# A vision tower with a per-token feed-forward interleaved: the token timetable a quarter of a quarter round earlier, one TensorE job per slot

## The chip, the cores and the metric

The kernel runs on one core of one Trainium2 chip. The metric is the device time of one execution in microseconds (us), median of the runs shown. Engines are TensorE (PE; its weight loads PEld), VectorE (DVE), ScalarE (ACT), GpSimd (POOL) and SyncE (SP, which only issues DMAs and waits). Everything is float32.

## What is computed

The input is 64 images of 64x64 pixels with 3 channels. Cut to what matters:

```python
h = layer_norm(x @ fc0_w + fc0_b)                    # width 32
for i in range(4):                                   # the tower
    x1 = irfft2(mix(rfft2(h)[24 x 12 modes], w[i]))  # spectral convolution
    h = layer_norm(x1 + h @ conv_w[i].T + conv_b[i])
    if i < 3: h = gelu(h)
h = gelu(gelu(h @ fc1) @ fc2) @ fc3                  # one number a pixel: (64, 64, 64)
h = layernorm(h + relu_attention(h))                 # per image, 64 tokens of 64
h = layernorm(h + product_key_ffn(h))                # the costly token part
# product_key_ffn: 8 heads; two score matrices of 64 keys, the best 16 of each, the best 16
# of their 256 sums; gather 16 rows (key and value, 128 numbers) a head and token from a table
# of 32768 rows; weight and sum them; causal softmax attention over 64 tokens; project
```

## The kernel before, in words

**Two strands.** The tower works through 8 rounds (`GROUPS`), each of 8 images. The token part works on tiles of 128 tokens (2 images), 32 tiles in all, four for each round. The tokens of round g's images are worked on during round g+1, between the tower's instructions; those of the last round follow after the tower (the tail). Round 0 therefore has no token work, rounds 1 to 7 have it, and the tail has nothing else. Rounds 0 and 1 are written out, rounds 2 to 7 are one loop body, so all of these run the same order.

**The tower.** A round has five stages. Stages 0 to 3 are alike: 16 steps (pointwise product or convolution, square, sum, reciprocal root, transposes, the DFT along the width), 9 more slots in which that pipeline drains, and then the modes: `f3` (DFT along the height, 2 slots), `mix` (six chunks of 48 small matmuls, the mixing of the channels, 6 slots), `ts`, `hi` and `t3` (back-transforms, 5 slots). In the mixing chunks PE fills two banks, and ACT (line 572) and DVE (line 716) each evict one of them in four copies; `ts` (line 437) waits for all of them. The last stage has 26 slots: 16 steps, with the fully connected layers seven slots behind.

**Slots.** At the end of each of these 178 places a round, every engine calls `slot()`, which issues the token events of that slot, in the order of a list that all engines share (`ORDER_0`, `ORDER_1`, `ORDER_G` for rounds 2 to 7, `ORDER_T` for the tail, in which everything stands in slot 0). An event has a part on some engines and none on the others. So a late event on DVE also makes DVE's tower work of the next slot late.

**A tile's events.** `PRE`: fetch the tokens (`hin`, a DMA of SP), first attention and normalisation (`hT`, `qkv`, `att`, `ctx`, `res1`, `ln1`, `h1T`), scores (`qpk`, `sim0`, `sim1`), the two top-16 searches on DVE (`A...`, `B...`), `best`, `index`, the third search (`C...`), `sub` and nine pick operations (`pick0eq` to `pick2sum`) that yield the rows to gather. POOL then issues 128 indirect DMAs a tile (line 1083), 16 a head, into two buffers; head u needs the buffer that `sum` of head u-2 has freed. Four `scale` events a head on ACT (line 1193) wait for a quarter of the gather each; `fold` and `sum` on DVE (lines 1337, 1343, 1347) add the 16 rows. `POST`: the second attention (`h1Tq` to `res2`, with `expa`, eight exponentials on ACT, ahead of `pT0`), `ln2` and `store`. ACT evicts most jobs (line 1175); it must wait with `sim0` and `sim1` until DVE has finished the search before (line 1271).

**Jobs.** Twenty of a tile's events (`JOBS`) are matmul jobs of PE. All of them use one PSUM bank, so each job waits on PE until ACT or DVE has read the job before it (`pe.wait_ge(self.s_read, f)` in `pe_event`), and PE's tower work stands behind that wait. Lines of the jobs: `hT` 1109, `qkv` 1111 to 1113, `att` 1115, `ctx` 1117, `res1` 1119, `h1T` and `h1Tq` 1121, `qpk` 1124, `sim` 1129, `qT` 1133, `kT` 1137, `s0` and `s1` 1143, `pT` 1147, `o0` and `o1` 1151, `oT` 1155, `res2` 1158.

**The timetable.** `tile_events` gives each event a time in units of a quarter round (UNIT, one tile's share of a round). `timetable` turns the time into a slot, by `TIME` for the gathered rows' sums (an estimate of when each slot ends) and by `ROOM` for all others (a share of room that each slot is thought to have); a mixing slot has by far the most room, 3.5 against 1.0 or less for most.

## Time and profile before

| | us |
|---|---|
| median of three runs | 6834.09 |
| lowest and highest | 6821.73, 6841.02 |
| the profiled execution: time | 6840.01 |
| the profiled execution: span of its trace | 6838.2 |

| engine | busy us | share |
|---|---|---|
| PE matmul | 4902.8 | 72% |
| DVE | 4540.7 | 66% |
| POOL | 4131.8 | 60% |
| ACT | 4004.9 | 59% |

The span is what lies between the first and the last instruction of the trace; the execution's own time is 1.8 us longer. The chain that ended last is 39% PE, 22% DVE, 13% POOL, 13% issue and 10% ACT, so no engine holds the whole span: the shares are averages over rounds of one kind and a tail of another.

### The profile page before, as it was taken

What the parts mean: (1) busy time and instruction counts of PE and PEld (TensorE: products, weight loads), DVE (VectorE), ACT (ScalarE), POOL (GpSimd) and SP (SyncE); (2) the same over time, 40 slices, a digit from 0 to 9 for tenths busy, and PEclk for the clock granted to TensorE, in tenths of its full rate; (3) what the DMA queues carried; (4) which work ended last, traced back from release to release, by engine and by line L of the source; (5) the groups of instructions that cost most, each with busy time, mean ns of one, the idle gap of its engine ahead of it and who ended that gap; (6) DMA issues with size and microseconds to landing.
All of it is one profiled execution on the core that took longest, in us unless ns stands there. A gap on an engine that the chain in (4) does not pass through costs nothing.

```text
span 6838.2 us, 135984 instructions
## 1 busy us (share of the span) xinstructions
PE 4902.8 (72%) x44522; PEld 3841.9 (56%) x44522; DVE 4540.7 (66%) x14790; ACT 4004.9 (59%) x9660; POOL 4131.8 (60%) x4100
## 2 busy tenths in 40 slices
PE   8888877877778787788778877777778777821111
PEld 7865766466646666376655766366655666411111
DVE  5556776677767776678766776678766777644441
ACT  5555665766566665766656665766657665732322
POOL 0000566676656766666766766567666676577775
PEclk9898887887777777878877777978878877855555
DMA  1000121122112221112211221122211222111111
GB/s 40 22 15 18 55 68 51 54 60 60 58 48 61 61 60 56 54 58 60 63 50 51 65 63 57 42 61 71 60 50 54 60 69 60 39 52 52 52 52 42
DMA packets 182079, 362.72 MB, mean 53 GB/s; under 512 B 88000, under 2 KB 90048, under 8 KB 181184
## 3 DMA queue, kind: packets, MB, share of 16 engines
q0 software_dynamic: 131072, 268.70, 13.8%
q1 hardware_dynamic: 50256, 84.79, 3.9%
q8 instruction: 376, 6.16, 0.4%
q14 instruction: 375, 3.07, 0.1%
HBM read 351.10 MB, written 2.10 MB: 52 GB/s over the span
## 4 chain that ended last, share of the span: by engine, by line
PE 39%; DVE 22%; issue 13%; POOL 13%; ACT 10%; SPq 1%; DMA 1%; DVEq 0%; ACTq 0%; POOLq 0%
POOL ffn L1083 13%; PE psum L312 4%; PE psum L437 4%; PE psum L425 3%; PE psum L447 3%; PE psum L296 3%; DVE dk L716 3%; PE psum L283 3%; PE psum L407 3%; PE psum L284 2%; ACT ffn L1193 2%; PE psum L275 2%; PE psum L344 2%; DVE ffn L1240 2%; PE psum L303 2%
## 5 line engine op out<-in xcount | busy, mean ns | idle before, releaser
L1083 POOL DMA_INDIRECT ffn<-in_kv,ffn x4096 | 4131.6, 1009 | 2670.3 <-issue 1947.1
L1193 ACT ACTIVATE ffn<-ffn 128x128 f32<-128x128 f32 x4096 | 1299.5, 393 | 675.3 <-DMA ffn<-in_kv,ffn 672.2
L623 DVE TENSOR_REDUCE ssq<-sq 128x16 f32<-128x512 f32 x640 | 437.2, 683 | 460.1 <-ACT yz L497 428.2
L283 PEld LDWEIGHTS psum<-wconv,h 128*128 128x128 f32 x4096 | 529.9, 200 | 215.2 <-ACT yz L497 117.0
L494 ACT ACTIVATE sq<-psum 128x512 f32<-128x512 f32 x640 | 380.5, 594 | 441.4 <-PE psum L284 281.6
L283 PE MATMUL psum<-wconv,h 128*128 128x128 f32 x4096 | 585.6, 288 | 51.8 <-ACT yz L497 49.6
L1337 DVE TENSOR_TENSOR ffn<-ffn 128x1024 f32<-128x1024 f32 x256 | 313.2, 1224 | 421.0 <-ACT ffn L1193 408.2
L296 PEld LDWEIGHTS psum<-cst,yz 128*128 128x128 f32 x2560 | 315.3, 152 | 475.0 <-issue 246.5
L312 PE MATMUL psum<-cst,pl 128*128 128x96 f32 x4096 | 570.4, 287 | 14.3 <-DVE pl L662 14.3
L296 PE MATMUL psum<-cst,yz 128*128 128x128 f32 x2560 | 442.1, 299 | 181.5 <-DVE yz L654 95.9
L425 PE MATMUL psum<-xg,wm 32*64 32x32 f32 x18432 | 480.2, 273 | 114.2 <-DVE dk L716 61.5
L716 DVE COPY dk<-psum 32x192 f32<-32x192 f32 x768 | 367.0, 478 | 287.2 <-PE psum L425 262.4
L312 PEld LDWEIGHTS psum<-cst,pl 128*128 128x128 f32 x4096 | 541.5, 206 | 19.8 <-issue 12.8
L425 PEld LDWEIGHTS psum<-xg,wm 32*64 32x64 f32 x18432 | 461.6, 200 | 151.7 <-issue 148.6
L284 PE MATMUL psum<-xg,cst 96*128 96x512 f32 x1024 | 539.2, 608 | 0.0
L572 ACT ACTIVATE dk<-psum 32x192 f32<-32x192 f32 x768 | 373.1, 486 | 280.7 <-PE psum L425 253.0
L662 DVE COPY pl<-psum 128x512 f32<-128x512 f32 x512 | 350.0, 686 | 189.3 <-PE psum L312 186.2
L654 DVE TENSOR_TENSOR yz<-yz,rs 128x512 f32<-128x512 f32 x640 | 436.6, 682 | 2.2
L504 ACT ACTIVATE h<-psum,lnc 128x512 f32<-128x512 f32 x512 | 398.4, 778 | 40.0 <-PE psum L296 36.0
L437 PE MATMUL psum<-cst,dk 128*96 128x64 f32 x1536 | 253.7, 368 | 176.2 <-DVE dk L716 139.7
L497 ACT ACTIVATE yz<-psum 128x512 f32<-128x512 f32 x640 | 379.2, 593 | 0.0
L437 PEld LDWEIGHTS psum<-cst,dk 128*96 128x96 f32 x1536 | 248.2, 279 | 182.7 <-issue 173.7
(145 smaller groups left out, 8906.4 us busy)
## 6 DMA issues: line engine op xcount, KB each, us to landing
wm<-in_modes SPq DMA_DIRECT2D x192, 384.0 KB
ffn<-in_kv,ffn POOLq DMA_INDIRECT x4096
tower<-pl SPq DMA_DIRECT2D x512, 2.0 KB
h<-in_x SPq DMA_DIRECT2D x64, 48.0 KB
ffn<-in_consts SPq DMA_DIRECT2D x1, 1497.0 KB, 8.1
ffn<-tower SPq DMA_DIRECT2D x32, 32.0 KB, 1.7
out<-ffn SPq DMA_DIRECT2D x32, 32.0 KB
cst<-in_consts SPq DMA_DIRECT2D x1, 818.0 KB, 4.5
```

Source lines behind the costliest of these rows:

```text
L283: mm(y[:, j * P:(j + 1) * P], blk, w, start=(j == 0), stop=False, skip_group_check=True)
L284: last = mm(y, fwi[0:96, (r % 2) * P:(r % 2 + 1) * P], gi[0:96, at:at + BANK], start=False, stop=True, skip_group_check=True)
L296: last = nc.tensor.transpose(t_bank[:, j * P:(j + 1) * P], z[:, j * P:(j + 1) * P], ident)
L312: last = mm(a_bank[at % 2][:, j * 96:(j + 1) * 96], p[:, j * P:(j + 1) * P], fw, start=True, stop=True)
L425: last.append(mm(out, wm[rows, w0:w0 + 64], xs[rows, x0:x0 + 32], start=True, stop=True))
L437: last = mm(out[0:96, m * 64:(m + 1) * 64], m2[:, at:at + 96], cbd2, start=True, stop=True)
L504: A(pixel_run(h, i // 8, i), t_bank.rearrange("p (j x) -> p j x", x=P), fn, scale=lnc[:, 0:1], bias=lnc[:, 1:2]).then_inc(s_h, 1)
L623: V.tensor_reduce(ssq[:, b * 64 + (i % 4) * 16:b * 64 + (i % 4 + 1) * 16], sq[:, (i % 2) * BANK:(i % 2 + 1) * BANK].rearrange("p (a c) -> ...
L654: V.tensor_tensor(z, z, r, ALU.mult).then_inc(s_z, 1)
L716: last = V.tensor_copy(mix_dst(m2, n, part), mix_src(src, part))
L1083: self.nc.gpsimd.indirect_dma_start(out=self.gb[:, at:at + 128], out_offset=None, in_=self.d["kv"], in_offset=bass.IndirectOffsetOnAxis(ap ...
L1193: last = A(row, row, ACT.Identity, scale=self.wt[:, n * TOPK + k:n * TOPK + k + 1])
```

## The change

All token events move 0.25 of a unit earlier, that is a sixteenth of a round (`EARLY`). Between themselves only `expw` and `norm` move (0.65 to 0.69 and 0.69 to 0.73). The timetable gets rules for the slots:

- a slot takes one matmul job; in a slot of the modes (`JOB_SLOTS` false) a job is only put if the two slots before have none; otherwise it moves on to a later slot;
- of the events that are neither jobs nor sums a slot takes no more while it holds three or more;
- the `PRE` events of all tiles are one chain in order, and so are the `POST` events (before, each tile had its own), and each event keeps behind the one before it in its chain.

The rules end at the tail, where everything still stands in one slot.

```diff
+EARLY = -0.25
...
-    start, end = 0.04, 0.88
+    start, end = EARLY + 0.04, EARLY + 0.88
...
-    events += [(0.65, "expw"), (0.69, "norm")]
+    events += [(EARLY + 0.69, "expw"), (EARLY + 0.73, "norm")]
...
-            events.append((0.97 + (u + (p + 1) / PARTS) / HEADS, "scale%d%d" % (u, p)))
-        events += [(0.99 + (u + 1) / HEADS, "fold%d" % u), (1.0 + (u + 1) / HEADS, "sum%d" % u)]
-    events += [(at, kind) for kind, at in POST]
+            events.append((EARLY + 0.97 + (u + (p + 1) / PARTS) / HEADS, "scale%d%d" % (u, p)))
+        events += [(EARLY + 0.99 + (u + 1) / HEADS, "fold%d" % u), (EARLY + 1.0 + (u + 1) / HEADS, "sum%d" % u)]
+    events += [(EARLY + at, kind) for kind, at in POST]
...
+JOB_SLOTS = ([True] * STEP_SLOTS + [False] * sum(len(at) for at in MODE_SLOTS.values())) * LAYERS + [True] * LAST_SLOTS
...
-        chain = (tile, "sums" if sums else "post" if kind in AFTER else "pre")
+        chain = (tile, "sums") if sums else "post" if kind in AFTER else "pre"
...
         if sums:
-            s = max(s, ready[tile, "pre"])
+            s = max(s, ready["pre", tile])
         s = max(s, ready.get(chain, 0))
+        if kind in JOBS:
+            while s < GROUPS * SLOTS and (s in taken or not JOB_SLOTS[s % SLOTS] and not taken.isdisjoint((s - 1, s - 2))):
+                s += 1
+            taken.add(s)
+        elif not sums:
+            while s < GROUPS * SLOTS and placed.get(s, 0) >= 3:
+                s += 1
+        placed[s] = placed.get(s, 0) + (not sums)
         ready[chain] = s
+        if chain == "pre":
+            ready["pre", tile] = s
```

The change adds 12 lines above the token part, so a token line n stands at n+12 (line 1109 becomes 1121, and so on); the tower's lines keep their numbers.

How the rows move on PE, first in the mixing chunks of stage 3 of round 1. Each `L425` row is a number of the small matmuls, 48 a chunk; the rows with `ffn` are token jobs. Before:

```order
L425 MATMUL psum<-xg,wm 64x32 x48
L1109 MATMUL psum<-cst,ffn 64x128
L1111 MATMUL psum<-ffn 64x128
L1112 MATMUL psum<-ffn 64x128
L1113 MATMUL psum<-ffn 128x64
L425 MATMUL psum<-xg,wm 64x32 x48
L1115 MATMUL psum<-ffn 128x128
L1117 MATMUL psum<-ffn 64x128
L1119 MATMUL psum<-ffn 128x64
L425 MATMUL psum<-xg,wm 64x32 x48
L1121 MATMUL psum<-cst,ffn 64x128
L425 MATMUL psum<-xg,wm 64x32 x48
```

The same place in the changed kernel:

```order
L407 MATMUL psum<-cst,dk 128x96 x24
L425 MATMUL psum<-xg,wm 64x32 x48
L1141 MATMUL psum<-ffn 128x256 x2
L425 MATMUL psum<-xg,wm 64x32 x144
L1155 MATMUL psum<-ffn 128x128 x4
L425 MATMUL psum<-xg,wm 64x32 x96
L437 MATMUL psum<-cst,dk 96x64 x24
L1141 MATMUL psum<-ffn 128x256 x2
L447 MATMUL psum<-cst,cw 128x256 x12
```

Six jobs stood within the first four chunks (`hT` and `qkv`; `att`, `ctx` and `res1`; `h1T`) and more behind them; now one stands behind the first chunk (`sim0`) and one behind the fourth (`s0`).

The second place is the end of the last round on PE and the beginning of the tail, behind the loop's branch. Before:

```order
L473 COMPARE_AND_BRANCH
L1133 MATMUL psum<-ffn 128x128 x4
L1109 MATMUL psum<-cst,ffn 64x128
L1111 MATMUL psum<-ffn 64x128
L1112 MATMUL psum<-ffn 64x128
L1113 MATMUL psum<-ffn 128x64
L1115 MATMUL psum<-ffn 128x128
L1117 MATMUL psum<-ffn 64x128
L1119 MATMUL psum<-ffn 128x64
L1121 MATMUL psum<-cst,ffn 64x128
L1124 MATMUL psum<-ffn 128x128 x4
L1137 MATMUL psum<-cst,ffn 128x128 x4
```

In the changed kernel:

```order
L473 COMPARE_AND_BRANCH
L1149 MATMUL psum<-cst,ffn 128x128 x4
L1141 MATMUL psum<-ffn 128x256 x2
L1155 MATMUL psum<-ffn 128x128 x4
L1141 MATMUL psum<-ffn 128x256 x2
L1155 MATMUL psum<-ffn 128x128 x4
L1159 MATMUL psum<-cst,ffn 128x128 x4
```

The jobs `hT` to `qpk` of a round's first tile have left the tail; they stand in the last seven slots of the round before the branch.

## Rows read from the trace of the kernel before

**Rows 1.** The page: busy time of the engines; busy tenths and granted clock in 40 slices.

```profile
PE 4902.8 (72%) x44522; PEld 3841.9 (56%) x44522; DVE 4540.7 (66%) x14790; ACT 4004.9 (59%) x9660; POOL 4131.8 (60%) x4100
...
PEclk9898887887777777878877777978878877855555
```

**Rows 2.** Busy time of each engine by stretches: rounds 0, 3 and 7, the tail.

```profile
core 0: us, PE busy (x) PEld busy (x) DVE busy (x) ACT busy (x) POOL busy (x), PEclk, DMA share, GB/s
18.00:568.00 550.00, 497.28 (x5188) 393.59 (x5186) 293.50 (x636) 308.85 (x566) 0.00 (x0) 0.90 0.06 19
...
2094.00:2879.00 785.00, 614.42 (x5566) 482.07 (x5565) 565.77 (x1848) 499.02 (x1209) 518.35 (x513) 0.79 0.20 57
...
5227.00:5993.00 766.00, 602.68 (x5558) 472.14 (x5557) 564.50 (x1847) 497.64 (x1208) 514.60 (x507) 0.81 0.20 58
5993.00:6838.00 845.00, 142.51 (x509) 109.37 (x509) 316.87 (x1292) 250.89 (x809) 616.38 (x633) 0.50 0.17 50
```

**Rows 3.** The same view: chunks of round 0; round 3's first steps and its mixing chunks.

```profile
89.00:107.00 18.00, 14.01 (x517) 13.69 (x510) 11.51 (x24) 12.04 (x27) 0.00 (x0) 0.57 0.24 69
...
2094.00:2157.00 63.00, 59.14 (x290) 53.07 (x290) 41.12 (x102) 42.10 (x104) 43.61 (x45) 0.58 0.24 69
...
2200.00:2235.00 35.00, 19.74 (x528) 18.37 (x522) 32.32 (x130) 24.54 (x67) 20.51 (x20) 0.52 0.24 73
...
2349.00:2384.00 35.00, 16.87 (x526) 15.81 (x519) 32.42 (x177) 18.88 (x47) 20.09 (x22) 0.58 0.26 77
...
2501.00:2540.00 39.00, 24.60 (x522) 21.51 (x522) 29.20 (x147) 20.38 (x50) 29.56 (x31) 0.51 0.28 84
...
2664.00:2709.00 45.00, 26.43 (x543) 22.71 (x536) 22.61 (x85) 21.39 (x54) 28.96 (x32) 0.51 0.25 72
```

**Rows 4.** What PE waited for in rounds 2 to 7: total, times, longest, us.

```profile
PE psum L1147 <- ACT ffn L1202: 47.7, 6, 8.0
PE psum L1155 <- DVE ffn L1360: 40.5, 6, 6.8
PE psum L1129 <- DVE ffn L1352: 36.4, 12, 5.1
...
PE psum L1109 <- DMA ffn<-tower: 19.1, 6, 3.8
```

**Rows 5.** What ACT waited for in rounds 2 to 7.

```profile
ACT ffn L1193 <- DMA ffn<-in_kv,ffn: 106.8, 44, 5.8
...
ACT ffn L1175 <- DVE ffn L1271: 71.4, 18, 5.5
```

**Rows 6.** Groups by line and shape: a fold, a search pass, a pick operation.

```profile
L1337 DVE TENSOR_TENSOR ffn<-ffn 128x1024 f32<-128x1024 f32 x256 | 313.2, 1224 | 421.0 <-ACT ffn L1193 408.2 <-DVE ffn L1238 4.3 <-DVE ffn L1257 1.1
...
L1240 DVE FIND_INDEX8 ffn<-ffn 128x8 uint32<-128x64 f32 x1024 | 201.9, 219 | 0.3
...
L1319 DVE TENSOR_TENSOR ffn<-ffn 128x1600 f32<-128x1600 f32 x64 | 116.2, 1816 | 0.4
```

**Rows 7.** Timeline of ACT: `sim1`, stage 0, round 3; `scale00`, stage 2; `expa`, last stage.

```profile
2182.10 0.60 ACT L1175 ACTIVATE ffn<-psum 128x512 f32<-128x512 f32 x1 [4.93 <-DVE ffn L1271]
...
2465.76 1.28 ACT L1193 ACTIVATE ffn<-ffn 128x128 f32<-128x128 f32 x4 [5.58 <-DMA ffn<-in_kv,ffn]
...
2804.17 1.28 ACT L1202 ACT_TABLE_LOAD   x1
2805.47 0.40 ACT L1202 ACTIVATE ffn<-ffn 128x128 f32<-128x128 f32 x1
```

**Rows 8.** Timeline of POOL at the tower's end; ACT behind the last gather; the store.

```profile
5983.14 0.95 POOL L1083 DMA_INDIRECT ffn<-in_kv,ffn  x1 [7.51 <-DVE ffn L1324]
...
5994.53 0.95 POOL L1083 DMA_INDIRECT ffn<-in_kv,ffn  x1 [0.30 <-issue]
...
6803.85 1.28 ACT L1193 ACTIVATE ffn<-ffn 128x128 f32<-128x128 f32 x4 [3.75 <-DMA ffn<-in_kv,ffn]
...
6835.94 0.33 SPq L1069 DMA_DIRECT2D out<-ffn  x1
```

More of the change, by code:

```diff
@@ L914 @@
 SLOTS = len(TIME)
+JOB_SLOTS = ([True] * STEP_SLOTS + [False] * sum(len(at) for at in MODE_SLOTS.values())) * LAYERS + [True] * LAST_SLOTS
 def timetable():
-    table, ready = [], {}
+    table, ready, taken, placed = [], {}, set(), {}
     for at, kind, tile in EVENTS:
```

## The prediction, made before the changed kernel was run

> **What bounds the kernel now.** I read the page first. No engine is above 72% [rows 1], so a share of the span explains nothing, and the work must be cut by rounds. That is the second view [rows 2]. Round 0, without token work, takes 550 us; round 3, with four tiles, 785 us; the tail 845 us. The reader is to see two regimes. In a round all four engines work, and none is full: PE 614 of 785 us, DVE 566, POOL 518, ACT 499. Token work adds 235 us a round, 59 us a tile. In the tail PE works 143 of 845 us and POOL 616. POOL issued its last 633 gathers there, without pause: the first row behind the tower's end shows 0.30 us of idle before it, and the last piece of ACT begins at 6803.85 [rows 8]. From 5993 to about 6802 that is 1.28 us a gather. So the tail is bound by the number of gathers left when the tower ends, plus 34 us of the last tile's chain behind them (6803.9 to 6838.2).
>
> The third view cuts round 3 into its mixing chunks [rows 3]. Six chunks take 18 us in round 0, and 35, 35, 39 and 45 us in stages 0 to 3 of round 3, 154 in all. DVE is busy 32.3, 32.4, 29.2 and 22.6 of these, that is 92%, 93%, 75% and 50%. Stages 0 and 1 are therefore bound by DVE, which has 11.5 us of its own evictions there (round 0) and 21 us of searches and picks. Stages 2 and 3 are not; there the matmul jobs stand in groups, and each waits for the one before to be read. The fourth view says who waits for that [rows 4, 5]. In rounds 2 to 7, six rounds, PE waits 47.7 us in all with `pT0` for the exponentials, 40.5 us with `oT` for an eviction that DVE has queued behind picks, 36.4 us with `sim` behind `s0` or `s1`, 19.1 us with `hT` for its tokens. ACT waits 106.8 us for gathers and 71.4 us, 18 times, with the scores for the search before.
>
> **The change, part by part.** The sum is made against the profiled execution's 6840.0 us, which is 0.09% above the median of 6834.1.
>
> Counted in the order of the instructions, the 80 jobs of a round stand like this, before and after: steps 19 and 31, drain slots 28 and 20, mixing chunks 21 and 7, other mode slots 4 and 7, last stage 8 and 15. Slots with two jobs or more: eight before, none after. Gathers, scales, folds and sums keep their slots exactly, because 0.25 of a unit is two heads of eight: head 2 of a tile now stands where head 0 stood.
>
> *1. Mixing chunks: -26 us a round.* A pick on 1600 elements costs 1.8 us, a search pass of eight FIND_INDEX8 at 0.22 us about 1.8 us, a fold 1.2 us [rows 6]. Summed that way, DVE's token work in the chunks was 24, 24, 21 and 15 us in stages 0 to 3 (measured, less 11.5 each: 21, 21, 18, 11 [rows 3], so my count is too high by 1/0.83, as some of it falls behind the chunks). After the change the same count gives 14, 25, 20 and 11 us, scaled 12, 21, 16 and 9. With 11.5 us of evictions and the 92% that a DVE-bound stage reaches: 25, 35, 30 and 23 us, 113 in all. Seven lone jobs at 1 us, and `pT0`, which in stage 2 now stands in the same slot as `expa` (8 us, its wait of today [rows 4]), make it 128 against 154.
>
> *2. Named waits outside the chunks: -21 us.* `oT` will stand two or three slots behind `o1`, or where DVE has no picks: 40.5/6 = 6.8 us. The first tile's search is over two slots before its `sim1`: 4.9 us [rows 7]. Head 0 of one tile is scaled two slots after its last pick today and waits 5.6 us for the gather [rows 7]; it gets ten slots. `hT` no longer stands two slots behind the fetch at the start of a round: 3.2 us (19.1/6) [rows 4]. I keep the other gather waits, because their slots stay.
>
> *3. `expa` of one tile: -3 us.* Today it stands amid the Gelus of the last stage. The row shows a table load of 1.28 us with the exponential 0.02 us behind it [rows 7], and the Gelu table must come back. The loads a round stay at eight; this pair moves to where ACT has gaps. The Trainium skill (ScalarE: Activation LUTs, What ACT_TABLE_LOAD costs) puts a switch at about 2.66 us, a drain behind the load included; by it this term would be some 3 us a round larger, 20 us over seven. The trace shows no such drain.
>
> *4. New waits: +8 us.* The third tile's `sim1` follows its first search by one short drain slot, as the first tile's does today (5 us [rows 7]); `h1T` now follows `ln1` by one short slot at the ends of stages 2 and 3 (3 us).
>
> *5. DVE work moved: +7 us.* The count gives +18 us in the other mode slots, +6 in drain slots, +4 in steps, -14 in the last stage. In mode slots most of it lies beside PE and DMA waits; I take half of the net 14.
>
> *6. Jobs moved into steps and last stage, 19: +11 us.* The steps are where PE is full (59 of 63 us in the first 16 slots of round 3 [rows 3]). The nearest price is PE's extra work, 614 less 497 us over 80 jobs [rows 2], 1.5 us a job as the upper end; 0 is the lower, in a slot where PE waits anyway. I take 0.6, as the last stage is bound by ACT.
>
> Together -24 us a round; bounds from the terms -10 and -36 (term 1 between -14 and -34, terms 5 and 6 between 0 and +35, the waits of terms 2 and 4 all or half real).
>
> *7. Tail: -47 us.* The last tile of round 7 gets its last pick in slot 11 of the last stage, not 21. Before, its gathers began 10 us before the tower ended [rows 8]. Now heads 0 to 2 fall before that end: head 0 at slot 11, head 1 when slot 15 has freed its buffer, head 2 at slot 20, done about when the tower is. 592 gathers are left instead of 633: 41 x 1.28 = 52 us less. Head 3 then waits some 5 us for the sum of head 1, which stands among the tail's first DVE work. Bounds -30 and -60. On SP the fetch of the next round's first tile moves into slot 18 of the last stage, behind the stores of slot 16, which are all that it needs, and behind a load of input; four pairs of stores are queued behind it. I take 0 for that: some 9 us lie between, against the 3.8 us that this fetch is late today.
>
> *8. Work moved from the tail into the tower: +15 us.* A quarter of a tile at 59 us.
>
> Steps 1 to 6 hold for seven rounds (round 1 lacks some jobs of older tiles, round 0 only gains seven at its end): 7 x -24 = -168. The sum is 6840.0 - 168 - 47 + 15 = 6640 us, and 6 less against the median: **6635 us**. Its own range, 7 x -36 to 7 x -10 with the tail's bounds, is 6540 to 6745.
>
> **Rivals.** *The gathers become the bound (0.20).* POOL needs 512 x 1.28 = 655 us a round, 83% of 785 but 86% of 761; eight heads in a row stand in slots that last hardly longer than the 20 us of one head. For it: ACT's 106.8 us of waiting today. Against it: a third of them, 5.6 us a round, belong to one pick that comes late [rows 7]. If half of the gain comes back as such waits, seven rounds give -84: 6840 - 84 - 32 - 6 = 6718 us.
>
> *The waits only change place (0.10).* DVE has the same 272 us of token work a round (566 less 294 [rows 2]), and if its backlog, not the jobs, is what delays PE, rounds stay at 785 and only the tail counts: 6840 - 32 - 6 = 6802 us. For it: stages 0 and 1 at 92% of DVE. Against it: stages 2 and 3, 28 us longer than their DVE work would make them at 92%.
>
> *Slower (0.05).* A lone job in a full step costs what the dearest lone one does today, 3.8 us with `hT` [rows 4], say 3: 19 x 3 = 57 us instead of 11. That turns -24 into +22 a round: 6840 + 154 - 32 - 6 = 6956 us. It decides where a moved job costs over (24 + 11)/19 = 1.8 us. Against it: 19 such jobs stand in steps today, and a step stretch is not 19 x 3 us longer than in round 0.
>
> *The clock gives more (0.08).* PE's granted clock was 0.90 in round 0, 0.79 in round 3 and 0.81 in round 7, which took 766 us with the same work [rows 2]; 9.5 us for each hundredth, if the clock is the cause. With fewer waits of 4 to 8 us the clock, which is one of two levels at a time (1.2 and 2.4 GHz), may stay up longer: two hundredths more than in my sum give -38 in place of -24, 6840 - 266 - 32 - 6 = 6536 us. The Trainium skill (TensorE: Matmul & The Clock Gate, Why this matters for your kernels) has PE lose half its clock when it idles between bursts, and would have this gain come by itself. The rows agree that tail and mixing chunks run near 0.5, but in the chunks of round 0, without any token work, it was 0.57 too [rows 3].
>
> **Chances.** Forecast 0.57, the rivals 0.20, 0.10, 0.05 and 0.08. A measurement of this kernel can tell about 0.3%, 20 us, from no change. The forecast, the gathers, the clock and half of the "change place" case are faster by more: 0.90. The rest of that case is 0.05 for no difference, and 0.05 is slower. The range that leaves out the slower case, "change place" and part of the clock's is 6550 to 6790.
>
> **What would show it.** Right: mixing chunks of stage 3 below 30 us; the waits `oT` for DVE and `hT` for the tokens gone; round 3 near 760 us; about 592 gathers behind the tower's last instruction, and the end still 34 us behind the last gather. Wrong: rounds of 785 us with new waits of PE for DVE (then DVE's backlog was the cause), waits of ACT for gathers well over 18 us a round (then POOL), or longer steps with PE full (then the moved jobs).

## The result: 1.0% faster, with two thirds of the gain behind the tower's end

| kernel | median us | ratio to before (95%) | profiled span | tower's end | behind it |
|---|---|---|---|---|---|
| before | 6827.9 | | 6838.2 | 5993.0 | 845.2 |
| changed | 6768.1 | 0.9902 (0.9889 to 0.9916) | 6772.8 | 5973.6 | 799.2 |

The forecast was 6635 us. The medians are of four executions each. The tower's end is the end of its last instruction on DVE (`fc3`, L675), and the rest is the tail.

Rounds 0, 3 and 7 and the tail, in the view of [rows 2]:

```profile
18.00:580.00 562.00, 505.91 (x5208) 399.04 (x5207) 296.25 (x651) 310.74 (x572) 0.00 (x0) 0.90 0.06 19
2088.00:2866.00 778.00, 624.26 (x5565) 492.79 (x5563) 564.88 (x1848) 497.06 (x1208) 518.27 (x512) 0.79 0.21 58
5205.00:5974.00 769.00, 628.30 (x5543) 496.93 (x5541) 563.46 (x1847) 495.37 (x1204) 514.56 (x509) 0.77 0.21 58
5974.00:6773.00 799.00, 135.79 (x487) 104.76 (x487) 307.47 (x1269) 239.87 (x774) 575.11 (x596) 0.50 0.19 50
```

Against [rows 2]: round 0 is 12 us longer, round 3 is 7 us shorter (forecast 24), round 7 is 3 us longer, and the tail is 46 us shorter with 595 gathers left instead of 633 (the last row counts one more, which straddles the cut). The mixing chunks of round 3, against [rows 3]:

```profile
2185.00:2213.00 28.00, 17.01 (x500) 16.12 (x500) 25.48 (x37) 18.67 (x47) 18.36 (x17) 0.51 0.30 85
2342.00:2375.00 33.00, 17.77 (x482) 16.62 (x474) 31.18 (x87) 23.08 (x65) 18.92 (x16) 0.51 0.25 70
2501.00:2535.00 34.00, 14.45 (x494) 13.59 (x486) 29.89 (x147) 23.80 (x66) 19.94 (x21) 0.58 0.29 80
2658.00:2685.00 27.00, 19.35 (x513) 17.89 (x507) 22.62 (x95) 19.03 (x48) 14.88 (x16) 0.50 0.30 86
```

They fell from 35, 35, 39 and 45 us to 28, 33, 34 and 27: 32 us of 154, more than the 26 forecast. So the round gave the gain back elsewhere. What PE waited for in the changed kernel's rounds 2 to 7, to be held against [rows 4] and against this line of the kernel before, same view:

```profile
PE psum L425 <- DVE dk L716: 46.4, 18, 4.1
```

The changed kernel:

```profile
PE psum L425 <- DVE dk L716: 111.0, 42, 4.9
...
PE psum L1133 <- DVE ffn L1239: 68.1, 18, 5.6
...
PE psum L1159 <- ACT ffn L1214: 47.7, 6, 8.0
PE psum L1121 <- DMA ffn<-tower: 35.9, 6, 6.4
...
PE psum L1141 <- DVE ffn L1364: 7.9, 6, 1.3
```

The wait of `oT` for DVE is gone and that of `sim` behind `s` fell from 36.4 to 7.9 us. `pT0` (L1159) kept its 47.7. In their place stand `h1T` behind `ln1` (L1133, 68.1 us) and nearly twice the wait of `hT` for its rows (L1121, 35.9 instead of 19.1). And the tower's own matmuls wait more for DVE: with the mixing matmuls (L425) it is 111.0 instead of 46.4 us. Summed over the whole of this view, PE's waits before token jobs fell from 330 to 213 us over the six rounds, while its waits for DVE before tower matmuls rose from 366 to 481. On ACT, gathers and searches before `sim1`, against [rows 5]:

```profile
ACT ffn L1187 <- DVE ffn L1283: 54.8, 12, 5.4
ACT ffn L1205 <- DMA ffn<-in_kv,ffn: 40.0, 24, 4.6
```

### The profile page after: what moved, and what is told of

Same layout as the page of the kernel before. It is cut to its first block, busy times and chain, and to the rows that moved or that the text cites. A ratio compares the mean times of both kernels' runs of the same rounds, so it can differ in the third digit from the quotient of the medians.

```text
span 6772.8 us, 135968 instructions
## 1 busy us (share of the span) xinstructions
PE 4999.1 (74%) x44522; PEld 3946.4 (58%) x44522; DVE 4535.5 (67%) x14790; ACT 3992.6 (59%) x9660; POOL 4114.5 (61%) x4100
## 4 chain that ended last, share of the span: by engine, by line
PE 42%; DVE 26%; issue 13%; POOL 11%; ACT 7%; SPq 1%; DMA 1%; DVEq 0%; ACTq 0%; POOLq 0%
POOL ffn L1095 11%; PE psum L283 4%; PE psum L312 4%; PE psum L284 4%; PE psum L437 4%; DVE dk L716 3%; PE psum L407 3%; PE psum L296 3%; PE psum L447 3%; DVE ffn L1252 2%; PE psum L344 2%; PE psum L425 2%; PE psum L303 2%; PE psum L459 2%; DVE ffn L1250 2%
## 5 line engine op out<-in xcount | busy, mean ns | idle before, releaser
L283 PE MATMUL psum<-wconv,h 128*128 128x128 f32 x4096 | 607.1, 295 | 68.5 <-ACT yz L497 68.5
L283 PEld LDWEIGHTS psum<-wconv,h 128*128 128x128 f32 x4096 | 543.3, 205 | 171.4 <-ACT yz L497 122.6
L425 PE MATMUL psum<-xg,wm 32*64 32x32 f32 x18432 | 472.4, 271 | 208.8 <-DVE dk L716 139.4
L312 PE MATMUL psum<-cst,pl 128*128 128x96 f32 x4096 | 603.6, 297 | 27.3 <-DVE pl L662 27.3
L425 PEld LDWEIGHTS psum<-xg,wm 32*64 32x64 f32 x18432 | 455.6, 197 | 235.1 <-issue 233.2
L312 PEld LDWEIGHTS psum<-cst,pl 128*128 128x128 f32 x4096 | 569.1, 215 | 39.7 <-issue 28.8
L284 PE MATMUL psum<-xg,cst 96*128 96x512 f32 x1024 | 560.7, 630 | 0.0
L303 PE MATMUL psum<-cst,h 128*128 128x128 f32 x2048 | 346.4, 297 | 30.6 <-DVE pl L662 30.3
L437 PE MATMUL psum<-cst,dk 128*96 128x64 f32 x1536 | 253.7, 368 | 143.7 <-DVE dk L716 114.4
```

What stands on the lines that cost most here:

```text
L283: mm(y[:, j * P:(j + 1) * P], blk, w, start=(j == 0), stop=False, skip_group_check=True)
L284: last = mm(y, fwi[0:96, (r % 2) * P:(r % 2 + 1) * P], gi[0:96, at:at + BANK], start=False, stop=True, skip_group_check=True)
L303: last = nc.tensor.transpose(b_bank[i % 2][:, j * P:(j + 1) * P], blk, ident)
L312: last = mm(a_bank[at % 2][:, j * 96:(j + 1) * 96], p[:, j * P:(j + 1) * P], fw, start=True, stop=True)
L425: last.append(mm(out, wm[rows, w0:w0 + 64], xs[rows, x0:x0 + 32], start=True, stop=True))
L437: last = mm(out[0:96, m * 64:(m + 1) * 64], m2[:, at:at + 96], cbd2, start=True, stop=True)
```

## The experiments

17 kernels ran on the chip, each beside the kernel before, 4 to 12 executions each. All are edits of the changed kernel. The ratio is to the kernel before of the same session, whose median lay between 6828 and 6838 us. The table gives, from each kernel's trace, the mean of rounds 2 to 6 by kind of slot, cut at the first ACT instruction of each slot. The first number is the time in us. Behind it stands the time in which DVE was busy with token work there, overlapping instructions counted once. "Modes" are the f3, ts, hi and t3 slots. A trace is one execution, and executions of the same kernel lie some 20 to 30 us apart (the kernel before: 6813 to 6845 in one session), 3 to 4 us a round. Differences of 2 or 3 us between two kernels in one column therefore say nothing by themselves.

| kernel | median us, ratio | tower's end, tail | steps | drains | chunks | modes | last | round |
|---|---|---|---|---|---|---|---|---|
| before | 6828 | 5993, 845 | 234/62 | 127/55 | 154/72 | 124/35 | 145/49 | 784 |
| changed | 6768, 0.990 | 5974, 799 | 230/62 | 140/64 | 122/64 | 135/44 | 150/39 | 778 |
| early_only | 6850, 1.002 | 6051, 800 | 222/55 | 146/65 | 142/83 | 126/33 | 155/37 | 790 |
| rules_only | 6718, 0.983 | 5874, 842 | 249/83 | 121/53 | 110/48 | 123/27 | 161/62 | 764 |
| hin_early | 6721, 0.984 | 5907, 802 | 228/62 | 138/64 | 122/65 | 137/44 | 143/39 | 768 |
| h1T_gap | 6989, 1.021 | 5946, 1042 | 231/62 | 133/64 | 125/63 | 126/33 | 156/51 | 771 |
| mix_jobs | 6757, 0.990 | 5949, 800 | 222/56 | 139/64 | 133/77 | 128/40 | 150/36 | 772 |
| h1T_hin | 6688, 0.980 | 5888, 798 | 230/62 | 134/64 | 125/63 | 126/33 | 150/51 | 765 |
| cap1 | 7601, 1.113 | 6815, 817 | 344/89 | 128/53 | 102/42 | 142/42 | 191/45 | 908 |
| early_half | 6752, 0.989 | 5919, 821 | 227/67 | 126/52 | 118/58 | 134/37 | 164/59 | 770 |
| one_job | 6783, 0.992 | 5981, 802 | 221/56 | 141/64 | 138/81 | 127/36 | 149/36 | 775 |
| best1 | 6691, 0.979 | 5892, 795 | 224/56 | 135/64 | 135/78 | 127/39 | 142/36 | 763 |
| best3 | 6749, 0.987 | 5908, 841 | 228/62 | 124/48 | 121/57 | 151/55 | 145/50 | 769 |
| drop_eighth | 6654, 0.973 | 5853, 802 | 232/59 | 132/59 | 120/61 | 128/40 | 148/38 | 759 |
| room_mild | 6820, 0.998 | 6016, 802 | 254/85 | 114/40 | 118/61 | 127/33 | 172/55 | 785 |
| room_late | 6909, 1.012 | 6102, 801 | 263/91 | 114/32 | 111/55 | 135/35 | 174/62 | 797 |
| room_steps | 6742, 0.987 | 5933, 798 | 274/100 | 121/55 | 117/64 | 121/30 | 139/24 | 772 |
| pT0_gap | 6742, 0.986 | 5949, 795 | 232/62 | 134/64 | 123/65 | 132/32 | 153/51 | 775 |
| pT0_gap_free | 6709, 0.981 | 5915, 797 | 225/58 | 141/64 | 134/80 | 127/35 | 142/36 | 769 |

### The two parts of the change alone

**early_only** has EARLY = -0.25 and `timetable()` as it was before. **rules_only**:

```diff
-EARLY = -0.25
+EARLY = 0.0
```

> The new kernel's quarter-period start with the placing rules of the kernel before (no one-job rule, no rule for the mixing chunks, no cap of three): the two parts of the change are taken apart. Theory A (the tail's gain belongs to the early start alone; the fetch behind the row stores comes with it and costs some 6 us in each round; the gain of the chunks belongs to the rules): some 595 gathers and 800 us behind the tower's end as in the changed kernel, chunks of rounds 2 to 6 back at 150 to 158 us, tower's end later than before by 20 to 60 us, ratio to before 0.996 to 1.002. Theory B (an early start gives the tail and costs next to nothing in the tower): tower's end within 10 us of before's plus 15, ratio 0.994 to 0.996. Theory C (the rules only undo what the early start itself spoils): tower's end earlier than before, ratio 0.99.

> The new placing rules with EARLY = 0: no tile starts earlier. Theory A: tail unchanged (some 633 gathers, 845 us), chunks of rounds 2 to 6 some 30 us shorter a round as in the changed kernel, no wait of the job hT of more than 3 us, modes and drains longer by 10 to 20 us a round; sum -5 to -15 a round, ratio 0.985 to 0.996. Theory B (the rules are neutral, the jobs cost the same wherever they stand): the tower's end within 15 us of before, ratio 0.998 to 1.002.

The early start alone takes 45 us off the tail and adds 58 to the tower: ratio 1.0020 (1.0005 to 1.0034). The rules alone take 119 us off the tower and nothing off the tail: 0.9830 (0.9815 to 0.9845). Theories A hold in that split. In detail they missed: rules_only is better than its range (0.985 at best), with the early start alone the chunks were 142 us, not 150, and in rules_only the steps and the last stage took the work (+15 and +16 us), not drains and modes, the round fell by 20 us instead of 5 to 15, and `hT` still waited up to 5.7 us. The rules are worth more without the early start (119 us of the tower instead of 77): together with it the tower ends 100 us later than in rules_only, for 43 us of tail.

### The fetch behind the row stores

**hin_early**:

```diff
-    events = [(start - 0.03, "hin")]
+    events = [(start - 0.05, "hin")]
```

> The changed kernel with the fetch of each tile's rows (hin) 0.05 instead of 0.03 of a period ahead of its first event: in the last stage it then stands in slot 17, ahead of the eight row stores of slot 18 on SyncE's queue, and its data are stored by then. Theory A (the wait of 6.4 us before hT.0 is SyncE's queue, eight stores of 0.8 us, and not the tower's data): that wait goes below 2 us in rounds 2 to 7, and the time falls by 4 to 7 us a round, 30 to 50 in all, ratio to before 0.983 to 0.986. Theory B (the wait is for the rows themselves, or something else is late right behind): the wait stays or moves to the next job, time within 10 us of the changed kernel's.

SyncE's timeline at the end of round 3, first the changed kernel:

```profile
2823.43 0.40 SPq L1081 DMA_DIRECT2D out<-ffn  x1
2824.49 6.51 SPq L194 DMA_DIRECT2D tower<-pl  x8
2831.44 0.37 SPq L1076 DMA_DIRECT2D ffn<-tower  x1
```

and PE's job `hT` there:

```profile
2833.31 0.39 PE L1121 MATMUL psum<-cst,ffn 128*64 128x128 f32 x1 [6.25 <-DMA ffn<-tower]
```

Then hin_early:

```profile
2810.58 0.39 SPq L1081 DMA_DIRECT2D out<-ffn  x1
2811.40 0.37 SPq L1076 DMA_DIRECT2D ffn<-tower  x1
2812.08 4.03 SPq L194 DMA_DIRECT2D tower<-pl  x5
```

In the changed kernel eight stores of 0.81 us each stand between the two small transfers. They belong to slot 18, and the fetch in that slot comes behind them, 1.9 us ahead of the job that needs it. One slot earlier, the fetch goes ahead of them, and PE's waits for it vanish from the list. Theory A holds: tower's end 67 us earlier, median 6720.6 (0.9838, 0.9824 to 0.9853), so some 44 us by the ratios. Over the eight rounds whose ends have such a fetch that is 5.5 us each, for a wait of 6.0 on average. In the two traces a round is 9.9 us shorter (expected 4 to 7), but the traced execution of the changed kernel is 7 us above its median and that of hin_early 10 below, and only 7 of the 9.9 lie in the last stage, where the fetch is. The pair h1T_gap and h1T_hin below differs by the same edit inside the rounds: 6.2 us a round, 7 in the last stage. So this wait was worth about its length. The Trainium skill (DMA: Bandwidth & Descriptors, Rules for kernel authors) says to issue a DMA early and wait on it late; the trace agrees, and what counted here was the fetch's place in SyncE's queue.

### `h1T` two slots behind `ln1`

**h1T_gap**, and **h1T_hin** (with hin_early's edit), where the rule holds only inside the rounds:

```diff
+GAPS = {'h1T': ('ln1', 2)}
...
         s = max(s, ready.get(chain, 0))
+        if kind in GAPS and s < GROUPS * SLOTS:
+            s = min(max(s, ready[GAPS[kind][0], tile] + GAPS[kind][1]), GROUPS * SLOTS)
...
-        ready[chain] = s
+        ready[chain] = ready[kind, tile] = s
```

> The changed kernel with one rule more: h1T at least two slots behind ln1. Theory A (the 5.6 us waits before h1T are the rest of a layer norm of some 6 us that the next slot meets too early): the named waits of h1T (65.8 us over all, and the issue gaps beside) fall below 15 us, the time falls by 5 to 13 us a round, 35 to 90 in all. Theory B (the wait is VectorE's queue as a whole, and what is moved behind it, the third and fourth tiles' searches, is late in its place): time within 15 us of the changed kernel's or above it, with longer waits in stage 3's modes and the last stage.

> h1T at least two slots behind ln1 inside the rounds only (the order behind the tower's end as in the changed kernel), together with the fetch of rows 0.05 of a period ahead as in hin_early. Theory A (run h1T_gap was spoiled only behind its tower's end, where my rule put each tile's choice behind the kT of the tile before; in the rounds it gained): tail back at 800 us, some 595 gathers; tower's end at 5880 to 5905 us (5906.7 in hin_early, less the 27 that h1T_gap gained in the rounds, as far as that was not the fetch's own wait); 6690 to 6720 us. Theory B (what the gap gained in the rounds was the wait of hT, which the other edit takes already): tower's end 5900 to 5920, 6715 to 6730 us.

h1T_gap missed, by my edit. It has neither the condition on the rounds nor the upper limit (`s = max(s, ready[GAPS[kind][0], tile] + GAPS[kind][1])`). Behind the tower's end all events have one slot number and are sorted by their time; there the gap pushed the choice of each tile behind the value work of the tile before. Its waits behind the tower's end:

```profile
PE psum L1154 <- DVE ffn L1364: 506.0, 4, 207.0
POOL ffn L1100 <- DVE ffn L1341: 255.0, 3, 85.1
```

`kT` (L1154) waits for sums of gathered rows, and the jobs queued behind it on PE are those from which the next gathers come. POOL stands still for 255 us, and the tail takes 1042 us. With the condition, h1T_hin gives 6687.8 us, 0.9796 (0.9774 to 0.9818), with tail 798 and tower's end 5888, inside theory A's bounds. `h1T`'s named waits fell to 15.8 us:

```profile
PE psum L1138 <- DVE ffn L1244: 15.8, 12, 1.6
```

The round became 3 us shorter than in hin_early, and 7 us shorter from the changed kernel to h1T_gap, where the named waits fell by 8.7 us a round (68.1 less 15.8 over six). By the ratios h1T_hin is 29 us better than hin_early, some 4 us a round. The edit also moved 10 us of VectorE work out of the modes (10 to 11 us shorter) into the last stage (6 to 7 us longer), so it isn't the price of the wait alone.

### Which rule did it

**mix_jobs** drops the rule for the chunks, **one_job** the cap of three as well:

```diff
-JOB_SLOTS = ([True] * STEP_SLOTS + [False] * sum(len(at) for at in MODE_SLOTS.values())) * LAYERS + [True] * LAST_SLOTS
+JOB_SLOTS = ([True] * STEP_SLOTS + [True] * sum(len(at) for at in MODE_SLOTS.values())) * LAYERS + [True] * LAST_SLOTS
...
-            while s < GROUPS * SLOTS and placed.get(s, 0) >= 3:
+            while s < GROUPS * SLOTS and placed.get(s, 0) >= 99:
```

> The changed kernel, but a matmul job may stand in each mixing slot (still one a slot): a round of its steady order then has 15 jobs and 42 VectorE pieces in the 24 mixing slots instead of 7 and 35, and 21 instead of 31 jobs in the steps. Theory A (my forecast's: jobs near each other in a chunk are what made the chunks long, a job in a step costs 0.6 us): chunks 12 to 24 us a round longer, steps 6 shorter; sum +6 to +18 a round, 6810 to 6890 us. Theory B (a VectorE piece costs some 1.3 us in a chunk and about as much in drains and modes, an isolated job next to nothing anywhere): chunks +9 to +13, modes -5 to -8, steps 0 to -3; sum -2 to +5 a round, 6755 to 6800 us.

> The changed kernel with the one-job-a-slot rule alone (jobs also in the mixing slots, no cap of three on the other events). With early_only (none of the rules; tower's end 6050.6), mix_jobs (one job a slot and the cap; 5948.6) and the changed kernel (all; 5973.6) it splits the rules. Theory A (one job a slot gives all of it: no slot in which TensorE waits for the eviction of the job before): tower's end 5940 to 5965, 6745 to 6775 us. Theory B (the cap gives a third or more, since with it fewer VectorE pieces come in a row): tower's end 5975 to 6015, 6780 to 6815 us.

Beside the early start, one job a slot takes the tower's end from 6050.6 to 5980.5, the cap to 5948.6, and the chunk rule puts it back to 5973.6 in the traces. By the ratios the chunk rule makes no difference: 0.9901 (0.9879 to 0.9922) without it, 0.9902 with it. So the rule that had most of my attention gives nothing here: chunks are 11 us shorter by it, steps 8 and modes 7 longer. Theory B holds for mix_jobs, though the round fell by 6 us and not by 2 at most, and for one_job: the one-job rule gives 70 us and the cap 32, about a third. The steps of mix_jobs are 8 us shorter (expected 3 at most), with ten jobs fewer and also 6 us of VectorE work fewer; what a job costs can't be read from that pair. Nor was it the grouping of jobs that made the chunks long: early_only, with its groups and 18 jobs there, has 142 us, one_job, with 15 lone ones and nearly the same VectorE work, 138; of one_job's 14 us a round, 6 lie in the last stage, 5 in the drains and 4 in the chunks.

### What VectorE work costs, by place

**drop_eighth** leaves out seven of the eight replacements of each drop piece, so its searches find values twice and other rows are gathered:

```diff
-                last = V.match_replace(x, sl(vals, h), x, NEG)
+                last = V.match_replace(x, sl(vals, h), x, NEG) if h == HEADS - 1 else last
```

> The changed kernel, where each of the 12 drop pieces of a round replaces the found values for one head of eight (the other heads' are left in, so their second eight choices repeat the first): 7 of 8 match_replace with its value load, 7 x (209 + 81) ns = 2.0 us of VectorE, is taken out of each piece. Theory A (a VectorE piece costs its place's stage about its own length, wherever it stands: the sections give 1.3 us a piece): a round 12 to 24 us shorter, tower's end 5800 to 5890. Theory B (most of the pieces lie in VectorE's idle time): 0 to 6 us a round, tower's end 5930 to 5975. The tail (gathers) stays at 795 to 805 us in both.

Rounds 2 to 6 of the changed kernel, and then of drop_eighth:

```profile
1315.00:5205.00 3890.00, 3137.50 (x27830) 2482.42 (x27829) 2824.84 (x9240) 2485.75 (x6041) 2592.07 (x2561) 0.78 0.21 58
```

```profile
1303.00:5100.00 3797.00, 3054.79 (x27829) 2409.25 (x27829) 2743.11 (x8400) 2485.05 (x6041) 2601.62 (x2561) 0.81 0.27 59
```

DVE was busy 81.7 us less, and the five rounds took 93 us less. Theory A holds for the sum: 16.3 us of VectorE work a round, 18.6 us of time. No engine looks full: DVE is busy 73% of the changed kernel's five rounds. Two things limit what this shows. By place the price was not the same: the steps lost 3 us of work and no time, drains 5 for 8 us, modes 4 for 7, chunks 3 for 2. And PE was busy 82.7 us less as well, with the same matmuls, at a granted clock of 0.81 instead of 0.78. The edit's whole effect is shown, not that all of it comes from DVE's time. The Trainium skill (Perfetto Trace Analysis, Identifying the Most-Contended Engine) sets PE's matmul busy share aside, judges PE by its useful work and by the share of its weight loads (64% here, 2482 of 3890 us), and says to optimize first the engine with the highest occupancy, which is DVE here, ahead of POOL and ACT; the run agrees that this pays.

**cap1** has a cap of one and hin_early's fetch; **early_half** hin_early's fetch and EARLY = -0.125.

> hin_early with a cap of one instead of three on the events without a job in a slot: VectorE pieces by place 32 in steps (18), 23 in drains (30), 19 in chunks (35), 19 in the other modes (18), 19 in the last stage (11). Theory A (a piece costs 1.3 to 1.5 us in a chunk, drain or mode, and 0.7 or less in a full step or the last stage, as the sections of before, changed, early_only and rules_only read together): chunks -16 to -24 us a round, drains -7 to -12, steps and last stage together +10 to +18; sum -8 to -20 a round, 6580 to 6670 us. Theory B (VectorE pieces cost the same wherever they stand, the chunks only give to the steps): within 20 us of hin_early, 6700 to 6740. Theory C (the steps' VectorE is the tower's bound, so pieces there cost more, and the third tile's chain comes so late that waits return): slower than hin_early by over 20 us.

> hin_early with EARLY = -0.125. Theory A (tail and tower add: half of the tail's gain of 45 us; the tower's loss of 33 us against rules_only comes from where the pieces fall, and here 27 instead of 11 stand in the last stage): tail 820 to 830 us, tower's end 5870 to 5895, 6695 to 6725 us. Theory B (the loss grows in step with the early start): tower's end 5885 to 5900, 6715 to 6725. Theory C (a tile that starts an eighth earlier gives its tail no full gather row): tail 840 or more.

cap1 is a clear miss of theories A and B, and C holds in its second half. The chunks gave 20 us as theory A said, but the choice of a tile ended so late that POOL had nothing to fetch. Waits in cap1's rounds 2 to 7:

```profile
POOL ffn L1095 <- DVE ffn L1336: 1125.4, 24, 68.0
...
ACT ffn L1205 <- DMA ffn<-in_kv,ffn: 617.0, 129, 19.3
```

L1336 is the end of the picks. ACT then stood at the scaling of late rows, with the tower's own activations queued behind. In the changed kernel POOL waited 3.0 us for it. early_half is slower than all its theories had it (expected at most 6725): the tail gave its half (821), but the last stage grew by 22 us for 20 us more of VectorE work, against hin_early.

**room_mild**, **room_late** and **room_steps** change the planner's weights only, on top of h1T_hin (room_mild shown), with `hin` of a round's first tile held behind its rows:

```diff
-ROOM = slot_ends(1.0, 2.0, 0.2, {"f3": 0.7, "mix": 3.5, "ts": 0.5, "hi": 0.7, "t3": 0.7}, (1.0, 1.5, 2.0))
+ROOM = slot_ends(1.4, 1.2, 0.2, {"f3": 0.3, "mix": 3.5, "ts": 0.3, "hi": 0.3, "t3": 0.3}, (1.2, 1.6, 2.4))
...
+        if kind == "hin":
+            s = max(s, tile // TILES * SLOTS + SLOTS - 9)
```

> h1T_hin with the planner's room weights shifted from drain slots and modes to steps and last stage (ROOM 1.4 a step, 1.2 a drain slot, 0.3 for f3, ts, hi and t3, 1.2, 1.6, 2.4 in the last stage; hin of a round's first tile never ahead of its rows): VectorE pieces 30 in steps (18), 17 in drains (30), 32 in chunks (35), 10 in modes (11), 23 in the last stage (18); jobs 35 in steps (31), 14 in drains (19). Theory A (price by place, as drop_eighth read: 0 in a step, its own length or more in a drain slot or mode, a third of it in a chunk; 1.35 us in the last stage; a job in a step 0.8 us): drains -15 to -25 us a round, steps 0 to +8, last +3 to +8; sum -5 to -18 a round, 6560 to 6650 us. Theory B (the same price everywhere, as cap1's and early_half's sections suggested): within 20 us of h1T_hin, 6670 to 6710. Theory C (the later choice of the fourth tile starves the gathers as in cap1): tail or rounds longer, over 6710.

> As room_mild with weights 1.6 a step, 0.8 a drain slot, 0.4 behind a reciprocal root, 1.6, 1.8, 2.4 in the last stage: VectorE pieces 34 steps, 11 drains, 30 chunks, 9 modes, 28 last; jobs 37 steps, 8 drains, 20 last. Theory A: drains -20 to -35 us a round against h1T_hin, last stage +10 to +18, steps +3 to +10; sum -5 to -15, 6570 to 6650 us. Theory B (uniform price): 6670 to 6710. Theory C (late choice starves the gathers): ScalarE waits for gathers in the rounds over 100 us a run, over 6710.

> As room_mild with weights 2.0 a step, 1.0 a drain slot, 0.3 in f3, ts, hi, t3, 1.0, 1.0, 1.2 in the last stage: VectorE pieces 45 steps, 22 drains, 33 chunks, 8 modes, 4 last; jobs 48 steps, 5 drains, 13 last. Theory A (a piece in a step is free up to some number): steps +10 to +20 (17 more jobs at 0.8), drains -15, last -15; sum -10 to -25 a round, 6510 to 6620 us. Theory B (uniform price): 6670 to 6710. Theory D (a step hides about one piece in three slots, as now, and no more: from there on each costs its length): steps +35 or more, 6700 to 6850.

Theory A, that steps hide VectorE work, fell three times. In room_mild the drains lost 20 us with 24 us of work and 5 jobs, and the steps gained some 23 with 23 and 4 jobs. In room_steps the steps gained 44 us with 38 us of work and 17 jobs, and its 6742 us lies in theory D's range: steps hide what stands there now, and all beyond it costs its length. drop_eighth, whose steps lost work and no time, speaks for D too; no run decides between D and a price of one throughout. Theory B's time is missed by all three. In room_steps the wait of `hT` for its rows is back, 51.4 us over six rounds, 8.6 a round. In room_mild and room_late the fourth tile's choice came late (theory C); ACT's waits for gathers rose from 74.0 us in h1T_hin to 110.0 in room_mild, which is 6 of the 20 us a round, and the rest has no shown cause. Waits in room_mild's rounds 2 to 7:

```profile
POOL ffn L1099 <- DVE ffn L1340: 290.4, 18, 39.8
ACT ffn L1209 <- DMA ffn<-in_kv,ffn: 110.0, 31, 11.1
```

To put one number on each place I fitted the section times of the table (all kernels but cap1, 18 of them) by least squares to the VectorE work in the section, its number of jobs and ACT's waits for gathers. A microsecond of VectorE work costs 0.99 us in steps, 1.02 in drains, 0.91 in the other modes, 0.58 in the chunks and 0.52 in the last stage; the fit misses a section by 2 to 5 us on average. A job costs 0.4 us in a step (error 0.2), 1.0 in a chunk (0.3), 1.2 in the last stage (0.4) and nothing clear of the error in drains and modes. This is an estimate, as the kernels aren't independent of one another, and single pairs differ from it: early_half paid 22 us for 20 in the last stage, drop_eighth got nothing back in the steps.

### Combinations, and the longest wait

**best1** is h1T_hin with jobs in all slots; **best3** the same rules at EARLY = 0 without hin_early's edit.

> h1T_hin with jobs also in the mixing slots: the three edits that each gained (fetch ahead of the stores, h1T two slots behind ln1 in the rounds, no rule for the chunks). Theory A (they add): h1T_hin's 6688 less the 12 to 25 us that mix_jobs gained on the changed kernel, 6660 to 6680 us. Theory B (mix_jobs gained because sim0 of the last tile left the chunks' first slot, which the h1T rule moves as well): 6685 to 6705 us.

> EARLY = 0 with one job a slot (also in the mixing slots), the cap, and h1T two slots behind ln1 inside the rounds. Theory A (the rules and the start add in the same way at either start): tower's end 5835 to 5870 (rules_only 5874 less 0 to 35), tail 845, 6685 to 6720 us. Theory B (at this start, 17 jobs fall into the chunks, and the chunk rule is what made them 110 us in rules_only): chunks 130 us or more, 6730 to 6780 us.

best1 gives 6690.9 us, 0.9792 (0.9778 to 0.9805), level with h1T_hin: theory B. best3, with 6749 us, is in theory B's range for the time, but not by its cause: the chunks are 121 us, between the two theories, and 55 us of VectorE work fell into the modes, which took 151 us.

**pT0_gap** and **pT0_gap_free** add to h1T_hin and to best1 a gap between `expa` and `pT0` (three slots and two):

```diff
-GAPS = {'h1T': ('ln1', 2)}
+GAPS = {'h1T': ('ln1', 2), 'pT0': ('expa', 3)}
```

> h1T_hin with pT0 at least three slots behind expa as well (inside the rounds), which takes away TensorE's longest single wait of a round, 8.0 us before pT0 in the third stage's mixing chunk. Theory A (a wait of TensorE in the rounds is worth its length, as the fetch's was in hin_early: 10 us a round for 6.3): 4 to 9 us a round, 6625 to 6660 us. Theory B (VectorE's work of 637 us a round and its order set the round; the wait stands beside VectorE work that is due anyway): within 12 us of h1T_hin, 6675 to 6700.

> best1 (jobs also in the mixing slots) with pT0 at least two slots behind expa inside the rounds. Theory A: 4 to 9 us a round below best1's 6691, 6630 to 6665 us. Theory B: 6680 to 6705.

The wait of 8.0 us before `pT0` is gone from the list in pT0_gap, and the kernel is slower: 0.9862 (0.9843 to 0.9880) instead of 0.9796 (0.9774 to 0.9818). Neither theory had that. pT0_gap_free, 0.9811 (0.9788 to 0.9834) against best1's 0.9792, is level within the intervals. Rounds 2 to 6 of pT0_gap grew by 10 us, though DVE's work and places are the same within 2 us. What PE waited for shows where the time went. First h1T_hin, then pT0_gap, six rounds each:

```profile
PE psum L425 <- DVE dk L716: 91.6, 36, 4.9
```

```profile
PE psum L425 <- DVE dk L716: 140.2, 54, 4.9
```

The wait for the exponentials, 47.7 us over six rounds, and 37.6 us of issue gaps before `pT0` went. The mixing matmuls' waits for DVE's evictions grew by 49 us, those of `ts` (L437) by 26, and those of the pointwise matmuls (L283) for ACT by 39. PE no longer stood before `pT0` and stood before DVE and ACT instead. The gap also moved other jobs (`o0`, `pT1`, `o1`, `oT`), so the price isn't that of one wait alone.

## Why the forecast was wrong, by its own steps

The direction and the range held, the size did not: the sum had 200 us less, and the ratio says 67.

1. *Chunks, -26 a round:* right in direction and a little small, -32. But the grouping of jobs was not what made the chunks long (one_job), and chunks don't shorten a round by what they lose: mix_jobs has them 11 us longer and still no longer round.
2. *Named waits outside the chunks, -21:* most left as named (`oT` for DVE, nearly two thirds of ACT's waits for gathers, a quarter of those for the search), that of `hT` nearly doubled. I added them up at their full length, as if every wait lay on the path. No run took just these away. Of other waits, the fetch's was worth its length, 8.7 us a round of `h1T` gave 3 to 7, and the 8.0 us of `pT0` nothing.
3. *`expa` out of the last stage, -3:* not tested by itself.
4. *New waits, +8:* `h1T` was priced 3 us a round and waited 11 (68.1/6). ACT's waits for the search (priced 5 more for the third tile) fell in number from 18 to 12. **The first failed step is the fetch's move on SP**, which stands under the tail at 0, with the sentence that the stores are queued behind it. They stand ahead of it, eight stores and 6.5 us: some 7 us a round, 44 us of the whole by the ratios.
5. *VectorE work moved, +7:* **the second failed step.** Drains and modes got 9 us each of such work and became 13 and 11 us longer, in the last stage 10 us left. I halved the price because the work would lie beside waits of others. By the fit drains and modes take nearly the full length and the last stage half of it: +18 - 5 = +13.
6. *Jobs moved into steps and last stage, +11:* 12 more in the steps at 0.4 us and 7 more in the last stage at 1.2 us, by the fit, are +13. The price of 0.6 for all was too high in a step and too low in the last stage.
7. *Tail, -47:* measured -46, 595 gathers for 592, at (6735.6 - 5973.6)/595 = 1.28 us each. The forecast held.
8. *Moved work, +15:* not separable. Round 0 became 12 us longer for its seven jobs, `hT`'s wait among them.

Outside the chunks, steps 2 to 6 summed to +2 us a round, and +26 was measured (drains +13, modes +11, last +5, steps -4, before rounding 25.7). Of the 24 missing, the fetch accounts for 7, VectorE's price for some 6, the jobs' for 2. The remaining 9 are open. The numbers of these parts are uncertain by 2 or 3 us each. Against all this stands -32 for -26 in the chunks: 24 less 6 is the 18 us by which -24 became -6.6 in rounds 2 to 6.

One thing that goes with the 9 is the clock. The forecast's sum kept it as it was. Rounds 2 to 6 of the kernel before, to be held against the line of the changed kernel above:

```profile
1305.00:5227.00 3922.00, 3074.80 (x27822) 2410.28 (x27820) 2827.64 (x9240) 2494.58 (x6040) 2607.24 (x2564) 0.79 0.20 58
```

PE issued the same matmuls and was busy 12.5 us a round longer (3137.5 less 3074.8 over five), at a granted clock of 0.780 instead of 0.791. So its idle time fell by some 19 us a round, and the round by 6.6 only. Rounds 2 to 6 of one kernel run the same instructions, and there a round with a clock lower by 0.01 took 4.7 us more (an estimate by least squares over 18 kernels' rounds; the forecast's rival had 9.5). By that, some 5 of the 9 us go with the clock. Whether the clock was their cause or fell for the same reason as the round grew, no run shows.

Of the rivals, "the waits only change place" had the cause nearest to what the runs show: DVE's backlog. PE's waits for DVE before tower matmuls grew by 115 us over six rounds, as much as its waits before token jobs shrank. Its time, 6802, was too high. The gathers did not become the bound: ACT's waits for them fell to 40.0 us. It takes a later choice, as in cap1, to bring that on. The clock gave nothing back: the rule that I drew from the Trainium skill (TensorE: Matmul & The Clock Gate, Why this matters for your kernels), that PE loses half its clock when it idles between bursts, would have had less idle time and a faster clock, and here PE's idle time fell and the clock with it, 0.79 to 0.78.

## What to carry to other kernels

Where several engines are busy 60 to 80% of a round, take work off one of them in an experiment before you price a move of its work: here, by the fit, a microsecond of VectorE work cost nearly a microsecond in steps, drains and modes and half of one in chunks and last stage, though VectorE was idle a quarter of the time. Waits of the engine with the most busy time may be worth their length, part of it, or nothing, as PE may only come to stand before the next engine; a wait for a transfer whose issue sits behind others on a queue is the first to try, and it is cured by moving the issue. Before a difference of a few us a round is explained, look at how far apart two executions of one kernel lie. And a rule that shifts events must be tried in the tail as well, where an order that is harmless in the rounds can starve the gathers: 240 us here.

## What was unexpected

Two waits of PE that look alike had opposite prices: 6.3 us of waiting for the fetch were worth some 7 us a round, 8.0 us before `pT0` less than nothing. PE's busy time grew by 12.5 us a round without one more matmul. The fastest kernels that compute all of it, h1T_hin and best1, are 2.0 and 2.1% faster than before; h1T_hin differs from the changed kernel by two small edits of the timetable. And rules_only, without any early start and without those edits, is at 0.9830, faster than the changed kernel's 0.9902.
